# Attention and routed experts on one core: a moving operand of 128 columns for the value products, and a block of scores moved behind the turn of the maxima

**Trace summary.** One profiled execution on the slowest core, in us unless ns is written; L12 is line 12 of the kernel. 1 busy time (PEld: TensorE's weight loads), 2 busy tenths in 40 slices (PEclk: granted clock), 3 DMA queues, 4 the chain that ended last, 5 costly groups with the idle time before them and its releaser, 6 DMA issues.

```text
span 252.5 us, 4745 instructions
## 1 busy us (share of the span) xinstructions
PE 241.5 (96%) x1647; PEld 215.0 (85%) x1647; DVE 111.5 (44%) x394; ACT 69.0 (27%) x127; POOL 55.5 (22%) x74
## 2 busy tenths in 40 slices
PE   8889999999999999999999999998998999999983
PEld 8557888888888888888888888997896999999982
DVE  3993423335433428326336444423841334333535
ACT  3313122213232223232123232204521333233300
POOL 2660000006000005700000700500561233343310
PEclk9975555555555555555555555558999999999998
DMA  7010000399999800100000110525339888993025
GB/s 208 4 34 9 3 0 0 98 189 191 183 157 288 275 6 1 53 11 3 0 0 0 34 33 3 149 91 158 139 105 310 255 292 244 296 291 105 31 93 169
DMA packets 28695, 28.47 MB, mean 113 GB/s; under 512 B 2224, under 2 KB 24368, under 8 KB 28672
## 3 DMA queue, kind: packets, MB, share of 16 engines
q1 hardware_dynamic: 27344, 25.26, 39.9%
q0 software_dynamic: 1184, 2.45, 2.8%
q10 hardware_dynamic: 144, 0.46, 0.5%
HBM read 18.98 MB, written 8.78 MB: 110 GB/s over the span
## 4 chain that ended last, share of the span: by engine, by line
PE 85%; DVE 6%; DMA 4%; issue 2%; POOL 1%; SPq 0%; ACT 0%; POOLq 0%; DVEq 0%
PE banks L690 15%; PE banks L515 11%; PE banks L513 11%; PE banks L446 10%; PE banks L511 10%; PE banks L723 7%; PE banks L472 6%; PE banks L439 5%; PE banks L522 3%; PE banks L565 2%; DMA y_all<-results 2%; PE banks L538 1%; DVE tokens L1091 1%; PE banks L479 1%; DMA tokens<-in_x 1%
## 5 line engine op out<-in xcount | busy, mean ns | idle before, releaser
L690 PE MATMUL banks<-xst,w_up 128*128 128x128 f32 x368 | 45.5, 277 | 1.6 <-issue 1.0
L690 PEld LDWEIGHTS banks<-xst,w_up 128*128 128x128 f32 x368 | 43.2, 193 | 2.9 <-issue 2.9
L806 ACT ACTIVATE probs<-banks 128x768 f32<-128x768 f32 x32 | 25.9, 810 | 58.0 <-PE banks L479 58.0
L513 PE MATMUL banks<-v_nat,probs 128*128 128x9 f32 x128 | 36.8, 362 | 0.0
L515 PE MATMUL banks<-v_nat,probs 128*128 128x9 f32 x128 | 36.8, 362 | 0.0
L511 PEld LDWEIGHTS banks<-v_nat,probs 128*128 128x128 f32 x128 | 34.5, 330 | 1.3
L515 PEld LDWEIGHTS banks<-v_nat,probs 128*128 128x128 f32 x128 | 35.0, 333 | 0.0
L513 PEld LDWEIGHTS banks<-v_nat,probs 128*128 128x128 f32 x128 | 35.0, 333 | 0.0
L511 PE MATMUL banks<-v_nat,probs 128*128 128x9 f32 x128 | 34.7, 345 | 0.0
L446 PE MATMUL banks<-cb 128*128 128x256 bf16 x128 | 32.8, 402 | 0.3 <-ACT qk_t L796 0.3
L1394 DVE TENSOR_TENSOR hid<-silu,banks 128x512 f32<-128x512 f32 x23 | 15.8, 687 | 29.7 <-PE banks L690 29.7
(11 more groups left out here) (136 smaller groups left out, 299.3 us busy)
## 6 DMA issues: line engine op xcount, KB each, us to landing
w_up<-in_up SPq DMA_DIRECT2D x23, 512.0 KB, 4.5
slots<-pads SPq DMA_DIRECT2D x8, 524.0 KB, 12.3
w_down<-in_L_ffn_w SPq DMA_DIRECT2D x8, 256.0 KB, 4.9
xs<-slots SPq DMA_DIRECT2D x23, 65.5 KB, 3.7
results<-zeros SPq DMA_DIRECT2D x1, 1024.0 KB, 8.4
y_all<-results SPq DMA_DIRECT2D x4, 256.0 KB, 3.9
k_in<-in_ctx SPq DMA_DIRECT2D x4, 128.0 KB, 3.0
token_no<-in_every_token SPq DMA_DIRECT2D x1, 512.0 KB, 6.2
```

The source lines that it names most:

```text
L513: nc.tensor.matmul(out_h[:, 1], p[:, P:SEQ], own[:, 0], start=True, stop=False, skip_group_check=True)
L690: last = nc.tensor.matmul(ps[:, j * P:(j + 1) * P], w_up[t % UP_BUFFERS][:, m * FFN + j * P:m * FFN + (j + 1) * P], xst[t % 2][:], start=T ...
L806: nc.scalar.activation(probs[g % 2][half][:], s2[half][:, :, 0:SCORE_COLS], ACT.Exp)\
```

**Old kernel.**

| | us |
|---|---|
| median of three runs | 254.67 (254.18 to 255.8) |
| the profiled execution | 254.32 |
| its span, first to last instruction | 252.5 |
| PE busy, share of the span | 241.5, 96% |
| DVE busy | 111.5, 44% |
| ACT busy | 69.0, 27% |
| POOL busy | 55.5, 22% |

**Computes.**

```python
x = x + _L0_xattn_ref(_layernorm(x, axis=-1), ctx_1024, ctx_1024)
x = x + _L0_ffn_ref(_layernorm(x, axis=-1), gate_w, gate_b, w1, w3, w2)
...
scores = jnp.einsum('bhtd,bhsd->bhts', qh, kh) / jnp.sqrt(jnp.float32(dh))
attn = jax.nn.softmax(scores + bias[None], axis=-1)
out = jnp.einsum('bhts,bhsd->bhtd', attn, vh)
```

**Modification.** Each of the 192 value products moves 128 columns instead of nine: v_nat becomes one row of 263 columns for each tile (15 x 9 + 128), and a product takes the 128 columns that begin at its head. Only the first nine of its results are the head's; the rest is written over by the heads that follow, or left unread. The two tiles' results in PSUM are now 192 columns apart; a write reaches at most to column 63 + 128. As all 263 columns are read, POOL sets both tiles to one in full at the start, each memset waited for, where it set only the columns of ones. The second edit moves the joined block 2, with its waits, from ahead of the turn of the maxima (and of the routing steps with it) to behind it.

```diff
--- before.py
+++ after.py
@@ -46,6 +46,9 @@
 QK_COLS = 3 * HEAD_DIM
 MAX_COL = QK_COLS + 4
 VCOLS = HEAD_DIM + 1
+MOVING = P
+VALUE_COLS = (HEADS - 1) * VCOLS + MOVING
+OUT_COLS = SEQ // 4 * 3
 HALF = HEADS // 2
 SCORE_COLS = SEQ + P
 FT = FFN // P
@@ -154,7 +157,7 @@
         nothing = sb("nothing", [P, 1])
         unused_silu = sb("unused_silu", [P, 1])
         zeros = sb("zeros", [P, TPB * D])
-        v_nat = [sb(f"v_nat{i}", [P, TPB, HEADS, VCOLS]) for i in range(2)]
+        v_nat = [sb(f"v_nat{i}", [P, TPB, VALUE_COLS]) for i in range(2)]
         probs = [[sb(f"probs{i}{h}", [P, 2, SCORE_COLS]) for h in range(2)] for i in range(2)]
         neg_mean = sb("neg_mean", [P, TILES])
         shift = sb("shift", [P, TILES])
@@ -248,7 +251,8 @@
 
         first_s1 = ((s1, banks[:, 5:7]), (banks[:, 2:4], s1), (banks[:, 5:7],))
 
-        heads_out = pv[:, 0:TPB * HALF * VCOLS].rearrange("p (t h c) -> p t h c", t=TPB, c=VCOLS)
+        sums_out = pv[:, 0:TPB * OUT_COLS].rearrange("p (t c) -> p t c", t=TPB)
+        heads_out = sums_out[:, :, 0:HALF * VCOLS].rearrange("p t (h c) -> p t h c", c=VCOLS)
 
         def diagonal(bank):
 
@@ -506,8 +510,9 @@
                 b, g = n // GROUPS, n % GROUPS
                 for j in range(2):
                     h = 4 * g + 2 * half + j
-                    own, p = v_nat[b % 2][:, :, h, :], probs[g % 2][half][:, j]
-                    out_h = heads_out[:, :, h % HALF, :]
+                    at, to = h * VCOLS, h % HALF * VCOLS
+                    own, p = v_nat[b % 2][:, :, at:at + MOVING], probs[g % 2][half][:, j]
+                    out_h = sums_out[:, :, to:to + MOVING]
                     nc.tensor.matmul(out_h[:, 0], p[:, 0:P], own[:, 0], start=True, stop=True,
                                      skip_group_check=True)
                     nc.tensor.matmul(out_h[:, 1], p[:, P:SEQ], own[:, 0], start=True, stop=False,
@@ -633,11 +638,6 @@
                     pe.wait_ge(v_ready, b + 1)
                     pe.wait_ge(exp_done[0], after(n + 1))
                     values(n, 0)
-                    if more[1] and more[3]:
-                        pe.wait_ge(exp_done[1], after(n + 1))
-                        pe.wait_ge(max_done[1], n + 3)
-                        pe.wait_ge(stack_kept, n + 4)
-                        scores_for_both((g + 1) % GROUPS, 1, (g + 3) % GROUPS)
                     if more[2]:
                         pe.wait_ge(max_split, n + 3)
                         pe.wait_ge(stack_kept, GROUPS * BATCH if last_one else n + 4)
@@ -652,6 +652,11 @@
                             pe.wait_ge(chosen_ready, b)
                             rank(b - 1)
                         turn_max()
+                    if more[1] and more[3]:
+                        pe.wait_ge(exp_done[1], after(n + 1))
+                        pe.wait_ge(max_done[1], n + 3)
+                        pe.wait_ge(stack_kept, n + 4)
+                        scores_for_both((g + 1) % GROUPS, 1, (g + 3) % GROUPS)
                     pe.wait_ge(exp_done[1], after(n + 1))
                     values(n, 1)
                     if not last_one and g:
@@ -962,8 +967,10 @@
                     pool.wait_ge(pv_done[1], after(GROUPS * (b - 1)))
                 for t in range(TPB):
                     src = k_in[:, t].rearrange("p (h c) -> p h c", c=HEAD_DIM)
-                    last = nc.gpsimd.tensor_tensor(v_nat[b % 2][:, t, :, 0:HEAD_DIM], src,
-                                                   none(HEADS), ALU.add)
+                    heads = v_nat[b % 2][:, t, 0:HEADS * VCOLS].rearrange("p (h c) -> p h c",
+                                                                          c=VCOLS)
+                    last = nc.gpsimd.tensor_tensor(heads[:, :, 0:HEAD_DIM], src, none(HEADS),
+                                                   ALU.add)
                 last.then_inc(v_ready, 1)
 
             def inverse_root(tiles, count):
@@ -984,7 +991,7 @@
             pool.wait_ge(k_high, 1)
             low_keys()
             for own in v_nat:
-                nc.gpsimd.memset(own[:, :, :, HEAD_DIM:VCOLS], 1.0)
+                link(nc.gpsimd.memset(own[:], 1.0))
             inverse_root(slice(TPB, TILES), 2)
             value_columns(0)
             nc.gpsimd.memset(pads[:], 0.0).then_inc(pads_zeroed, 1)
```

**After the run.** Change in run time: -17.8%.

The changed kernel takes 211.19 us (median of four runs, 208.06 to 212.22) against 254.46 of the kernel before: a ratio of 0.822, 95% interval 0.812 to 0.833. It was forecast at 209, between 200 and 227. The profiled execution has a span of 209.1 us against 252.5.

What follows compares the result with a forecast made beforehand. Attention was taken as bound by PE at half its clock. Span 252.5 - 51.1 (attention) + 2.8 (expert start) + 2.3 (clock falls) = 206.5; with 1.8 and 0.35 from span to median, about 209 us, range 200 to 227.

Steps and rivals of the forecast that it cites:

- The bound and the rise: Attention: PE-bound at clock 0.50; wide value products raise it 4.5 us after the first, at about 26 us.
- C: Rival: clock stays at 0.50 in attention, products cost up to 0.447 us; 258 us, or 255 unchanged; chance 0.09.
- D: Rival: clock rises but weight loads hold value products at 0.43 us; 238 us; chance 0.03.
- Width at the low clock: Value products in attention: 128 columns instead of nine add 0 to 0.02 us each; taken as 0.
- A group at the high clock: Four heads in attention: 5.6 us with a stacked group, 5.1 without, 5.75 for g = 1, against about 9.6.
- The first group of a batch: Batches 1 to 3, g = 0: DVE's closing steps (1.98 us) make it late; 5.9 us, then 6.5.
- The falls: Clock drops in attention after PE idles at g = 0; three cost 0 to 6.7 us, 2.3 taken.
- From the ranks to the slots: End of attention's ranks to first turned slots: 15.5 us without PE in the chain, so nothing gained there.
- The start of the experts: First up blocks at the low clock after PE idles: 2.8 us added, bounds 1.2 and 4.
- The move: Joined block 2 behind the turn: nothing at the low clock, 0 to 0.4 us a group at the high one.
- B: Rival: clock alternates through attention as PE gets gaps; 222 to 225 us, about 231 if two thirds low; chance 0.20.

Runs made afterwards that it cites:

- the repeat: The changed kernel run once more, with nothing altered: 211.1 us (208.54 to 212.6), ratio 0.828.
- the moments later: Changed kernel with a batch's moments moved on DVE behind the split of the next batch's first group: 204.29 us, ratio 0.805.
- the run with more fillers: Changed kernel with 110 instead of 30 filler products on PE ahead of the experts: 207.99 us, ratio 0.816.

**Why the prediction was right, step by step.**

**The bound and the rise.** Right. Attention was bound by PE at half its clock, the wide products raise it, and rivals C and D fell at once: the clock is 0.94, a product takes 0.22 us, and its load 203 ns instead of 333. The Trainium skill's rule for the load ("TensorE: Matmul & The Clock Gate", section "LDWEIGHTS (loading the stationary operand)"), without a term for the clock, does not hold here. The rise came 2.1 us after the first wide product, not 4.5, and in the profiled run of the repeat at 26.5 us, 4.7 after it. That group 0 still ended at 27.4, near the 27.5 of the forecast, is luck: its values had begun 0.7 later than in the kernel before, mostly as one small step of DVE had met an addition of POOL ahead of the first turn (0.73 us instead of 0.17).

**Width at the low clock.** Taken at nothing, and nothing it is: 0.43 us.

**A group at the high clock.** Forecast 5.75, 5.6 and 5.6 for the rest of batch 0, ending at 44.5; measured 5.8, 5.7, 5.6, ending at 44.49. The sum is right, its terms less so. The joined block was taken at 0.91 from the start of the trace, not as half of 1.49; it took 0.82 to 0.88, but the value product behind it 0.42 instead of 0.22, which no step considered. As this covers part of the split, PE waited for it about 0.14 us in groups 2 and 3, and not 0.31 in each group.

**The first group of a batch.** Mis-sized. Forecast 5.9 in batch 1 and 6.5 in batch 2, measured 7.2 in batch 1, with PE idle 2.0 us instead of 1.1. The step that failed is the 1.98 us for DVE's closing steps: the row is from the end of the last batch, where POOL had nothing to add. Between batches POOL's additions stretch two of them by 0.9 together. At the low clock they had met other steps (the stacked group ahead of them took 0.95 us, not 0.47).

**The falls.** Set aside: a third of what three falls would cost, 2.3 us; two came. After an idle time of 2.01 us the clock stayed up; after 2.63 it fell at 75.6 (back at 79.0), and after the wait of 1.51 at batch 3's first turn at 102.9 (back at 106.3). The profiled run of the repeat had the same three waits, and the clock fell after each; with the moments later it did not fall after 1.69. So the length of one wait does not tell whether a fall comes, and what does stays open. Stalls and falls together made batches 1 to 3 longer by 2.0, 3.0 and 2.0 us: ranks at 111.0 instead of 104.0, 4.7 more than the 2.3 set aside.

**From the ranks to the slots.** Mis-sized the other way: 13.1 us, not 15.5. The 15.5 was read as a chain without PE in it. But in the earlier trace rows the turned slots at 170.64 have no idle time ahead of them: PE's own fillers ended last there, and the slots had landed by then. From the ranks to the issue of the load it is 11.5 us before and 11.3 after; the load itself took 1.8 in the changed kernel. The clue was in the row.

**The start of the experts.** Forecast 2.8 us, measured 3.1 (85.0 against 81.9), of which the run with more fillers takes 2.9 away.

The two errors, 4.7 and -2.4, cancel in half: a span of 206.5 forecast, 209.1 measured. The range held without their help, but that the point came so close is luck.

**The move.** The prediction put it at 0 at the low clock and at 0 to 0.4 us a group at the high one. At the low clock it costs 0.2 a group, from the load that the turn had covered, which no step considered. At the high clock it costs 3 to 5 us in all, within the range given, but not by the wait for the split in each group that the forecast counted: PE waits no longer in all than in the old order, and the clock falls. So the first edit brings 48 us, and the second takes 3 to 5 back.

**The rivals.** B came in a mild form (two low stretches in attention, one ahead of the experts); with 64 columns it is what happens.

**What to carry to other kernels.**

An engine that is busy all the time may still run at half its clock: read the granted clock beside the busy share, and where a product's time is set by the load of its weights, columns moved beside it are free and may raise the clock for everything around. Once it is up, look for the next engine in line and for each place where PE now waits, as a wait can cost a second time, through the clock. A cost taken from a row holds for the neighbours that the row had: ask what runs beside the step after the change.

**What the runs showed of the hardware.**

- A product with 128 columns of fp32 weights takes 0.43 us at 1.2 GHz and 0.22 at 2.4, with 9 or with 128 columns moved.
- PE may be busy without a gap for 134 us and be granted 0.50 throughout, when value products of nine columns take 5.1 of the 9.6 us of a group. With 64 columns the stretch from 20 to 110 us was granted 0.58 (in a run of 254 us; others took 240), with 96 0.89.
- After the same waits of 2.01, 2.63 and 1.51 us the granted clock fell twice in one run of the same kernel and three times in another.
- A load of 128 columns begins under a running turn, but not under products of 32 rows: the first value product takes 0.23 us behind the one and 0.53 behind the other at the low clock, 0.22 and 0.42 at the high one.
- A DVE step with two inputs in SBUF grew from 0.29 to 0.76 us, a small one from 0.17 to 0.71, while POOL's additions ran beside it.
